# Filling and draining of a software-pipelined graph convolution and LSTM kernel, reordered across VectorE, ScalarE and GpSimd

**Trace summary.** One profiled execution on the slowest core, in us unless ns is written; L12 is line 12 of the kernel. 1 busy time (PEld: TensorE's weight loads), 2 busy tenths in 40 slices (PEclk: granted clock), 3 DMA queues, 4 the chain that ended last, 5 costly groups with the idle time before them and its releaser, 6 DMA issues.

```text
span 458.4 us, 8788 instructions
## 1 busy us (share of the span) xinstructions
PE 409.1 (89%) x2317; PEld 332.6 (73%) x2317; DVE 336.8 (73%) x868; ACT 329.4 (72%) x627; POOL 244.2 (53%) x250
## 2 busy tenths in 40 slices
PE   1698999999879999999999999998599987869964
PEld 1477787887658888999999999998587753423343
DVE  4979999954267576677666676667888999856676
ACT  1359788888887776777677787776368877869544
POOL 2448666655566555565455565556878878300000
PEclk9979999999999999999999999999779999989989
DMA  8700000000000000000000000000000000000017
GB/s 272 314 1 0 1 0 0 0 0 1 1 0 0 0 2 1 0 0 1 1 1 0 0 2 1 1 2 0 1 1 1 1 1 0 0 0 1 0 49 318
DMA packets 3626, 11.20 MB, mean 24 GB/s; under 512 B 785, under 2 KB 1169, under 8 KB 3217
## 3 DMA queue, kind: packets, MB, share of 16 engines
q1 hardware_dynamic: 3600, 10.90, 6.3%
HBM read 6.71 MB, written 4.19 MB: 24 GB/s over the span
## 4 chain that ended last, share of the span: by engine, by line
PE 43%; DVE 20%; issue 18%; POOL 7%; ACT 7%; DVEq 2%; DMA 1%; POOLq 1%; SPq 0%; ACTq 0%
PE ps L903 12%; PE ps L905 12%; PE ps L904 12%; PE ps L897 4%; DVE st L619 3%; DVE gates L761 2%; POOL h_lo L413 2%; DVE c L645 2%; DVE X L825 2%; DVE st L844 2%; POOL rstd L386 2%; PE ps L1014 1%; ACT h_hi L556 1%; ACT gates L495 1%; POOL gates L445 1%
## 5 line engine op out<-in xcount | busy, mean ns | idle before, releaser
L495 ACT ACTIVATE gates<-ps,lstm_bias 128x512 f32<-128x512 f32 (+2 forms) x264 | 140.3, 567 | 39.5 <-PE ps L905 35.0
L761 DVE TENSOR_TENSOR gates<-gates 128x336 f32<-128x336 f32 (+2 forms) x72 | 51.9, 721 | 57.4 <-ACT gates L510 57.4
L903 PE MATMUL ps<-h_hi,w_hi 128*128 (+3 forms) x264 | 86.6, 328 | 3.5 <-ACT gates L495 3.4
L903 PE MATMUL ps<-rec_hi,w_hi 128*128 (+3 forms) x240 | 80.8, 337 | 4.7 <-DVE rec_lo L717 4.6
L904 PE MATMUL ps<-h_lo,w_hi 128*128 (+3 forms) x264 | 84.1, 319 | 0.0
L905 PE MATMUL ps<-h_hi,w_lo 128*128 (+3 forms) x264 | 84.0, 318 | 0.0
L905 PE MATMUL ps<-rec_hi,w_lo 128*128 (+3 forms) x240 | 79.5, 331 | 0.0
L904 PE MATMUL ps<-rec_lo,w_hi 128*128 (+3 forms) x240 | 79.2, 330 | 0.0
L438 POOL TENSOR_TENSOR rec_lo<-gates,rec_hi 128x256 f32 (+5 forms) x48 | 44.6, 929 | 39.9 <-DVE rec_hi L765 39.9
L903 PEld LDWEIGHTS ps<-h_hi,w_hi 128*128 128x128 f32 x264 | 50.6, 191 | 9.4 <-POOL h_lo L413 2.5
L903 PEld LDWEIGHTS ps<-rec_hi,w_hi 128*128 128x128 f32 x240 | 45.7, 190 | 10.2 <-issue 4.4
(11 more groups left out here) (100 smaller groups left out, 794.0 us busy)
## 6 DMA issues: line engine op xcount, KB each, us to landing
out<-X SPq DMA_DIRECT2D x6, 512.0 KB, 2.7
X<-x SPq DMA_DIRECT2D x2, 1024.0 KB, 13.8
c<-lstm_w SPq DMA_DIRECT2D x1, 1792.0 KB, 10.2
X<-x SPq DMA_DIRECT2D x3, 512.0 KB, 7.0
out<-X SPq DMA_DIRECT2D x4, 256.0 KB, 2.0
X<-x SPq DMA_DIRECT2D x2, 256.0 KB, 3.9
graph_sb<-graph SPq DMA_DIRECT2D x1, 256.0 KB, 2.9
lin_sb<-lin_w SPq DMA_DIRECT2D x2, 128.0 KB, 13.2
```

The lines of the kernel that those rows point to most:

```text
L495: nc.scalar.activation(dst, ps[:, k_bank, 0:n], func, bias=bias).then_inc(done, 1)
L761: nc.vector.tensor_tensor(gates[:, q, O_, 0:n], gates[:, q, O_, 0:n], gates[:, q, G_, 0:n], ALU.mult).then_inc(hid_ready, 1)
L903: nc.tensor.matmul(out_at, w_hi[:, m, w], hi, start=start, stop=False)
```

**Old kernel.**

- median of 3 runs: 460.06 us (458.83 to 462.72)
- profiled execution: 460.17 us, its span 458.4 us
- busy in the span: PE 409.1 us (89%), PEld 332.6, DVE 336.8 (73%), ACT 329.4 (72%), POOL 244.2 (53%)
- chain that ended last: PE 43%, DVE 20%, issue 18%, POOL 7%, ACT 7%
- 0 to 12 us: PE busy 2.15 us, DVE 6.07, ACT 1.91, POOL 3.19
- 12 to 24 us: PE 7.19, DVE 11.62, ACT 4.49, POOL 6.49
- 50 to 86 us: PE 34.89, DVE 35.56, ACT 29.48, POOL 23.87
- 86 to 104 us: PE 17.93, DVE 12.42, ACT 15.27, POOL 11.11
- 104 to 120 us: PE 14.01, DVE 6.62, ACT 14.00, POOL 9.14

**Task.**

```python
h = maximum(layernorm(x), 0)
h = relu(einsum('ts,bsh->bth', adj, h @ Wg0 + bg0))
h = relu(einsum('ts,bsh->bth', adj, h @ Wg1 + bg1))
for p in 1..4:                     # windows of p nodes
    wins = h[:, :nw * p].reshape(B * nw, p, H)
    last = lstm_last(Wih[p-1], Whh[p-1], bih[p-1], bhh[p-1], wins)   # zero initial state, p steps
    h = h.at[:, arange(nw) * p + p - 1].set(last)
x = x + h
h = maximum(layernorm(x), 0)
A_norm = adj + eye;  deg = rows + columns - diagonal;  A_hat = A_norm * deg**-.5 * deg**-.5
h = relu(batchnorm(einsum('nm,bmd->bnd', A_hat, h) @ W1.T + b1))
x = x + batchnorm(h @ W2.T + b2)
```

**Change tried.**

- GpSimd's gate product and its h_lo subtraction of an iteration wait for the statistics that VectorE hands over right after it has normalised a tile, and the power -1/2 of the tile after it comes behind them, one tile further ahead than before.
- ScalarE normalises tiles 0, 1 and 2 straight from X, with scale and bias, in place of VectorE's normalising followed by ScalarE's ReLU.
- Two weights (0 and 6) are split in iterations 2 and 3, the other five in iterations 14 to 18, with their high parts copied by VectorE. Degrees and the scaled graph are made in iterations 14 to 18.
- The second convolution writes its PSUM bank by node and batch, so that the copy to h_hi and the subtraction to h_lo are flat; in iterations 16 to 20 VectorE makes h_hi.
- The graph is loaded after the second tile, its biases have a semaphore of their own and are first used after the first aggregation; a first sigmoid is run at the start.

```diff
@@ -29,6 +29,10 @@
...
 EPS = 1e-5
+W_EARLY, W_LATE = (0, 6), (1, 2, 3, 4, 5)
+W_ORDER = W_EARLY + W_LATE
+W_AT = (2, 3, 14, 15, 16, 17, 18)
+DIRECT = 3
 I_, F_, G_, O_ = range(4)
...
@@ -149,7 +153,7 @@
...
         gates = sb("gates", [P, 2, 4, TC])
-        cell1, hid1 = gates[:, 1, F_, :], c[:, 3, :]
+        cell1, hid1 = gates[:, 1, F_, :], c[:, W_EARLY[-1], :]
         f_in = sb("f_in", [P, TB, P])
...
@@ -176,6 +180,7 @@
...
         mhalf = sb("mhalf", [P, TB])
+        first_sigmoid = sb("first_sigmoid", [P, 1])
         deg3 = sb("deg3", [P, 4])
...
@@ -195,6 +200,7 @@
         graph_loaded = sem("graph_loaded")
+        gcn_b_loaded = sem("gcn_b_loaded")
         x_dma = [sem(f"x_dma{k}") for k in range(7)]
...
@@ -260,6 +266,10 @@
...
+        def chunk_of(t):
+            return next(k for k in range(len(X_CHUNKS)) if t < sum(X_CHUNKS[:k + 1]))
...
@@ -275,6 +285,14 @@
...
+        def by_batch(a):
+            return a.rearrange("p (t b) -> p b t", b=TB)
+        def flat_tile(h, t):
+            return h[:, ds(t, 1), :, :].rearrange("p a t b -> p (a t b)")
...
@@ -292,9 +310,10 @@
-            for i in range(n_stages):
-                body(i, 0, i)
-            with engine.Fori(n_stages, NT) as i:
+            peeled = max(n_stages, lead)
+            for i in range(peeled):
+                body(i, 0, min(i, n_stages - 1))
+            with engine.Fori(peeled, NT) as i:
                 body(i, 0, n_stages - 1)
...
@@ -348,19 +367,19 @@
...
                 t += n
-                if k == 0:
+                if k == 1:
                     sp.dma_start(graph_sb[:], graph).then_inc(graph_loaded, 16)
-                    sp.dma_start(gcn_b_sb[:], gcn_b.partition_broadcast(P)).then_inc(graph_loaded, 16)
+                    sp.dma_start(gcn_b_sb[:], gcn_b.partition_broadcast(P)).then_inc(gcn_b_loaded, 16)
                 if k == 3:
...
                     sp.dma_start(lstm_b_sb[:], lstm_b).then_inc(lstm_loaded, 16)
+            for k, n in enumerate(X_CHUNKS):
+                sp.wait_ge(x_dma[k], 16)
+                sp.sem_inc(x_ready, n)
             sp.dma_start(lin1_sb[:], lin1_w).then_inc(lin_loaded, 16)
...
             sp.dma_start(vec2_sb[:], vec2).then_inc(lin_loaded, 16)
-            for k, n in enumerate(X_CHUNKS):
-                sp.wait_ge(x_dma[k], 16)
-                sp.sem_inc(x_ready, n)
...
@@ -379,26 +398,36 @@
...
-            def layernorm_rstd(n, used):
+            def layernorm_rstd(n):
                 pool.wait_ge(ln_stats, n + 1)
-                at_least(pool, used, n)
+                if isinstance(n, int) and n <= DIRECT:
+                    at_least(pool, f_ready, n)
+                else:
+                    pool.wait_ge(xn_ready, n - DIRECT)
+                rstd_and_shift(n)
+            def rstd_and_shift(n):
...
-            def weights_lo(m):
-                pool.wait_ge(w_hi_ready, m + 1)
+            def weights_lo(k):
+                m = W_ORDER[k]
+                pool.wait_ge(w_hi_ready, k + 1)
                 nc.gpsimd.tensor_tensor(w_lo[:, m, :], w_raw[:, m, :], w_hi[:, m, :].bitcast(f32),
...
-            layernorm_rstd(0, xn_ready)
+            layernorm_rstd(0)
+            layernorm_rstd(1)
             def convolutions(i, first, last):
-                if first == 0 and not (isinstance(i, int) and i + 1 >= NT):
-                    layernorm_rstd(i + 1, xn_ready)
-                if isinstance(i, int) and i == 2:
+                statistics_ahead = first == 0 and not (isinstance(i, int) and i + 2 >= NT)
+                if statistics_ahead:
+                    pool.wait_ge(ln_stats, i + 3)
+                if isinstance(i, int) and i == NT - 1:
                     pool.wait_ge(deg_ready, 1)
...
@@ -410,18 +439,17 @@
...
                     pool.wait_ge(hid_hi_ready, t + 1)
-                    nc.gpsimd.tensor_tensor(tile_by_batch(h_lo, t),
-                                            hid1.rearrange("p (b t) -> p b t", b=TB),
-                                            tile_by_batch(h_hi, t).bitcast(f32),
+                    nc.gpsimd.tensor_tensor(flat_tile(h_lo, t), hid1, flat_tile(h_hi, t).bitcast(f32),
                                             ALU.subtract).then_inc(hid_lo_ready, 1)
-                if isinstance(i, int) and 2 <= i <= 5:
-                    for m in range(2 * i - 4, min(2 * i - 2, 7)):
-                        weights_lo(m)
+                if statistics_ahead:
+                    layernorm_rstd(i + 2)
+                if isinstance(i, int) and i in W_AT:
+                    weights_lo(W_AT.index(i))
             for i in range(6):
                 convolutions(i, 0, i)
-            with pool.Fori(6, NT - 1) as i:
+            with pool.Fori(6, NT - 2) as i:
                 convolutions(i, 0, 5)
-            for i in range(NT - 1, NT + 5):
+            for i in range(NT - 2, NT + 5):
                 convolutions(i, max(0, i - NT + 1), 5)
@@ -466,7 +494,9 @@
...
                 if first <= 1 <= last:
-                    layernorm_rstd(NT + n - 1, f_ready)
+                    pool.wait_ge(ln_stats, NT + n)
+                    pool.wait_ge(f_ready, NT + n - 1)
+                    rstd_and_shift(NT + n - 1)
             gather(0, 0)
...
@@ -477,15 +507,19 @@
...
         def _(act):
-            def weights_hi(m):
-                if m == 0:
+            act.wait_ge(mhalf_ready, 1)
+            nc.scalar.activation(first_sigmoid[:], mhalf[:, 0:1], ACT.Sigmoid)
+            def weights_hi(k):
+                m = W_ORDER[k]
+                if k == 0:
                     act.wait_ge(lstm_loaded, 32)
...
                 act.wait_ge(ln_ready, n + 1)
-                act.wait_ge(agg_done, n)
+                at_least(act, agg_done, n)
                 for b in range(TB):
...
@@ -498,7 +532,10 @@
...
             def relu_in(t):
-                act.wait_ge(xn_ready, t + 1)
+                if isinstance(t, int) and t < DIRECT:
+                    normalise(X[:, t:t + 1, :], t)
+                    return
+                act.wait_ge(xn_ready, t + 1 - DIRECT)
                 at_least(act, agg_done, t)
...
@@ -529,8 +566,6 @@
...
                     t = i - 5
-                    if isinstance(i, int) and i == 5:
-                        act.wait_ge(ahatT_ready, 1)
                     act.wait_ge(c_ready, t + 1)
...
@@ -550,14 +585,12 @@
...
                     lstm_gates(first_job(), 0)
-                if last >= 5:
+                if last >= 5 and first == 0:
                     t = i - 5
                     act.wait_ge(hid_ready, t + 1)
-                    nc.scalar.activation(tile_by_batch(h_hi, t), hid1.rearrange("p (b t) -> p b t", b=TB),
-                                         ACT.Copy).then_inc(hid_hi_ready, 1)
-                if isinstance(i, int) and 2 <= i <= 5:
-                    for m in range(2 * i - 4, min(2 * i - 2, 7)):
-                        weights_hi(m)
+                    nc.scalar.activation(flat_tile(h_hi, t), hid1, ACT.Copy).then_inc(hid_hi_ready, 1)
+                if isinstance(i, int) and i in W_AT[:len(W_EARLY)]:
+                    weights_hi(W_AT.index(i))
             skewed_loop(act, convolutions, 6)
...
@@ -653,17 +686,12 @@
...
             variance(1)
-            normalise(0)
             hand_over(1)
-            dve.wait_ge(row_bias_done, 1)
-            nc.vector.tensor_copy(row_bias[:], ps[:, 7, 0:P])
-            nc.vector.tensor_scalar(neg_row_bias, ps[:, 7, 0:P], -1.0, None, ALU.mult).then_inc(row_bias_ready, 1)
-            dve.wait_ge(row_bias_ready, 1)
-            dve.wait_ge(x_ready, 3)
+            dve.wait_ge(x_dma[chunk_of(2)], 16)
...
-                dve.wait_ge(graph_loaded, 32)
+                dve.wait_ge(graph_loaded, 16)
                 dve.wait_ge(ident_ready, 2)
...
@@ -686,7 +714,7 @@
...
                     dve.wait_ge(scaledT_done, 1)
-                    nc.vector.tensor_scalar(ahatT[:], ps[:, 7, 0:P], dinv[:, 0:1], None, ALU.mult
+                    nc.vector.tensor_scalar(ahatT[:], ps[:, 0, 0:P], dinv[:, 0:1], None, ALU.mult
                                             ).then_inc(ahatT_ready, 1)
...
@@ -694,7 +722,7 @@
...
                 if isinstance(i, int) and i == 5:
-                    dve.wait_ge(w_ready, 4)
+                    dve.wait_ge(w_ready, len(W_EARLY))
                 if isinstance(i, int) and i == 3:
...
@@ -705,9 +733,15 @@
...
                     nc.vector.tensor_tensor(hid1, gates[:, 1, O_, :], tanh1(t), ALU.mult).then_inc(hid_ready, 1)
+                if last >= 5 and first > 0:
+                    dve.wait_ge(hid_ready, i - 5 + 1)
+                    nc.vector.tensor_copy(flat_tile(h_hi, i - 5), hid1).then_inc(hid_hi_ready, 1)
                 if first == 0 and not (isinstance(i, int) and i + 3 >= NT):
-                    dve.wait_ge(x_ready, i + 4)
-                if first == 0 and not (isinstance(i, int) and i + 1 >= NT):
+                    if isinstance(i, int):
```

(46 more changed lines are left out.)

**Forecast.** VectorE was taken to bound the filling and long steady iterations, with TensorE nearly full behind and bounding after the change. Gains of 8 + 4 + 1 = 13 us from 460 gave 447 us, range 442 to 452.5.

**Effect.** Change in run time: -2.6%.

The changed kernel takes 447.68 us (447.19 to 449.38, 4 runs) where the kernel before took 459.44 us (458.16 to 462.72, 4 runs). The ratio is 0.974, 95% interval 0.970 to 0.979. The profiled executions have spans of 445.7 us and 458.4 us, 12.7 us apart.

The account below looks back on a forecast made before the run.

Parts of the forecast that it names:

- Filling: Stretch up to the first gate product: it would come at 22.5 us instead of 30.40, a gain of 8 us.
- The first reason: Before the first gate product: ScalarE normalises the first tiles about 2.5 us earlier, part of the 8 us.
- The second reason: Before the first gate product: degrees gone, one or two of four weight splits left, part of the 8 us.
- Steady iterations: Twelve iterations up to 102.99 us: VectorE's bound of 6.1 us each gives way to 5.75, a gain of 4 us.
- GpSimd's new chain: In each steady iteration: product, subtraction, power, shift, then normalising, nearly as long as TensorE's 5.6 to 5.9 us; 5.75 taken.
- Draining: From 102.99 to 119.22 us: flat h_lo and VectorE's h_hi shorten the hidden-state round, five weights and degrees enter; gain 1 us.
- the point from which all is the same: First product of the two-step LSTM at 119.22 us: what it gains was to reach the end one for one.
- The feared strided writes: Second convolution's strided PSUM writes: eight matmuls taking twice as long cost 14 us over 16 tiles; with late weights, 462 us.

**Why the prediction was right, and which of its terms were off.**

**The main cause.** The gain of 11.8 us is lost whole when one wait is taken out. With the wait, GpSimd's products start after VectorE has normalised a tile and handed its statistics over, so that in the steady iterations VectorE's normalising and its additions on SBUF no longer meet GpSimd's operations on 512 columns. Without it the changed kernel took 459.1 us, as much as the kernel before (459.4 us). Its filling stayed short, but the twelve iterations between the first gate product and that of iteration 16 took 77.7 us, against 68.0 with the wait and 72.6 in the kernel before. So the wait does two things: it takes away the collision of the kernel before, and it keeps off a second one, which the flat layout brings. It makes only part of the gain by itself: put alone into the kernel before, it gave 3.1 us (456.0 us). The rest needs the other parts beside it: without the flat layout the changed kernel took 452.5 us, with weights and degrees back in the filling 451.7 us. With the flat layout alone the kernel before got slower, 466.1 us. The parts do not add up one by one, because each decides whether another one's operations meet.

**What the two engines do to each other.** In the kernel before, four normalising operations that ran beside GpSimd's product took 2.1 us; after the change they take 1.11 us. An addition of 4 elements with both operands in SBUF took 1.24 us instead of 0.15 when a GpSimd subtraction had started 0.06 us ahead of it. VectorE's operations with one operand in PSUM took 0.68 us with GpSimd busy or not, and its statistics (one SBUF operand) 0.86 us for four in either case. The Trainium skill, page "SBUF — State Buffer", section "Who interferes with whom", says that a VectorE instruction in a 2-port mode, or with two SBUF inputs against a GpSimd instruction that reads SBUF, shares a pair of ports with GpSimd, and that whichever starts second is blocked until the first is through. The held-up addition agrees: in the changed kernel without the wait it ended at 69.04 us and the subtraction at 69.02. The normalising agrees if its operations run in a 2-port mode, which no row names. What does not agree is GpSimd's power on 4 elements, which takes 1.01 us and reads SBUF: VectorE's additions that start inside it are not held up, and the measurement decides. In a steady iteration of the changed kernel:

```profile
65.30 1.01 POOL L412 TENSOR_TENSOR rstd<-var_eps,mhalf 128x4 f32<-128x4 f32 x1
...
65.72 0.17 DVE L658 TENSOR_TENSOR half<-st 128x4 f32<-128x4 f32 x1
```

**Filling: 8 us predicted, 5.15 measured.** The prediction had the first gate product (the first product of the LSTM of window 1, which ends the filling) go from 30.4 us to 22.5, because ScalarE would normalise the first tiles 2.5 us sooner and the degrees and most weight splits would be gone. It came at 25.25 us.

The first reason failed. TensorE's first tile did start 2.2 us sooner (8.48 us against 10.65), but with VectorE normalising the first tiles it started at 8.68 us, the gate product came at 25.84 us and the kernel took 448.0 us, the same. The trace points to the order of the loads: in the kernel before VectorE's statistics of the second tile stand ahead of its first normalising and waited for the load until 7.42 us, in the changed kernel they started at 5.11. The kernel before, and then the kernel after:

```profile
7.42 0.87 DVE L619 BATCH_NORM_STATS2 st<-X 128x6 f32<-128x128 f32 x4 [2.27 <-DMA X<-x]
```

```profile
5.11 0.86 DVE L652 BATCH_NORM_STATS2 st<-X 128x6 f32<-128x128 f32 x4
```

The head start was then lost. VectorE took up the third tile at 10.51 us before and at 10.45 us after, where it had stood idle for 3.45 us until that tile had landed, which no reordering of the engines changes.

The second reason held. In the kernel before the degrees kept VectorE from 16.43 to 18.20 us, and two additions of 4 elements took 1.06 and 1.23 us beside a weight split instead of 0.16, 3.7 us together. TensorE's first block of the second convolution started at 23.80 us before and at 20.55 us after, which is 3.25 us of the 5.15. With weights and degrees put back, the first gate product came at 27.37 us and two of the iterations behind it took 7.0 and 6.1 us instead of 5.6, so that iteration 16 was 3.5 us later; the clock had a part in the first of these numbers, as it fell to 0.50 from 22 to 25 us there.

The other 1.9 us lie between that block and the gate product, 6.60 us before and 4.70 after, and there TensorE's clock differs. In the kernel before TensorE stood idle for 4.1 us up to 23.8 us, and from there to 30.4 us its granted clock was 0.54, the lower of its levels (1.2 GHz) nearly all the time; in the changed kernel it stood idle for 1.95 us up to 20.55 us, and the clock was 1.00 from there on. The kernel before, by stretch:

```profile
23.80:30.40 6.60, 6.60 (x27) 5.57 (x28) 5.69 (x24) 1.63 (x3) 3.61 (x5) 0.54 0.00 0
```

The four blocks of work in it took 3.5 us in a steady iteration at full clock (0.89, 0.89, 0.86 and 0.89 us), so TensorE's own work was about 3 us longer there; how much of that reached the gate product is not shown. Nor is it a sure part of the gain, as each kernel was profiled once: with the old layout the clock had a mean of 0.88 in the filling, and the first gate product came 1.4 us later than the changed kernel's for a change that does not touch the filling's waits.

**Steady iterations: 4 us predicted, 4.6 measured.** The prediction said that VectorE bounded at 6.1 us, that TensorE would bound behind it at 5.6 to 5.9, and took 5.75. Eleven iterations took 61.66 us, 5.61 each, with TensorE busy for all of it. The 6.1 us were a mean of unlike iterations: in the kernel before the three in which weights were still split took 5.80, 7.08 and 6.19 us, and the eight behind them 6.0 each. So the eight gained 3.1 us and the first three 2.3, of which a part belongs to the weight splits that left them and not to normalising. The twelfth gave back 0.7: it took 6.35 us, as the degrees were put there, and an addition of theirs beside a weight split took 1.41 us. The prediction also said that GpSimd's new chain was nearly as long. It was closer than that: with the subtraction at 1.57 us instead of 1.29 this chain does bound, at 5.87 us, in the changed kernel with the old layout and likewise (5.86 us) in the kernel before with the wait alone. So the flat layout, which the prediction counted only in the draining, is what lets the iteration reach TensorE's limit.

**Draining: 1 us predicted, 0.04 measured.** The prediction expected the flat h_lo and VectorE's h_hi to shorten the round through the hidden state, and this step failed. From iteration 16 to 19 the gate products took 14.02 us before and 14.02 after, and 14.00 with the weights elsewhere; up to the first product of the two-step LSTM it was 16.23 us before and 16.19 after. The round that bounds there is another: gate products and the second convolution on TensorE, then ScalarE's high part, VectorE's low part, and the next gate products. The kernel after, by time, one such round:

```profile
102.61 0.50 PE L947 MATMUL ps<-rec_hi,w_hi 128*128 128x512 f32 x1 [0.41 <-DVE rec_lo L751]
...
104.81 1.05 PE L941 MATMUL ps<-graph_sb,u 128*128 128x128 f32 x8
...
105.90 0.60 ACT L585 ACTIVATE rec_hi<-ps 128x512 fp32r<-128x512 f32 x1
...
106.53 0.69 DVE L751 SCALAR_TENSOR_TENSOR rec_lo<-ps,rec_hi 128x512 fp32r<-128x512 f32 x1 [1.21 <-ACT rec_hi L585]
...
107.28 0.50 PE L947 MATMUL ps<-rec_hi,w_hi 128*128 128x512 f32 x1 [1.41 <-DVE rec_lo L751]
```

**Two terms that the prediction did not have.** It took the first product of the two-step LSTM for the point from which all is the same. It is not: from that product to the first hidden state of the LSTM it took 7.5 us before and 5.8 after, a gain of 1.7 us. ScalarE used to make the last h_hi copies (1.14 us each) between the LSTM's gates; VectorE makes them now, and the same interval was 5.8 us with the old layout and VectorE's copies, 6.3 us with the flat layout and ScalarE's. Behind that the same code took 331.7 us before and 330.5 after. In all eight kernels it lay between 330.0 and 331.7 us, whatever the change, so this 1.2 us can't be put down to the change. The terms are 5.15 + 4.58 + 0.04 + 1.7 + 1.2 = 12.7 us, the difference of the spans. That the sum of 13 came out so close is luck: a filling forecast 2.9 us too high and a draining 1 us too high stood against iterations 0.6 us too low and 2.9 us that were not forecast.

**The feared strided writes cost nothing.** The strongest way to the other side was that the second convolution writes PSUM with a step of four elements and would take twice as long, 14 us in all. It did not. In a steady iteration the block behind its eight matmuls started 0.88 us after them before (63.71 and 64.59 us) and 0.89 us after the change (61.03 and 61.92 us), and the matmuls have a median of 275 ns in both. The Trainium skill, page "SBUF — State Buffer", section "Door 1: The DMA port swizzle", says of PSUM that "any non-contiguous PSUM access pattern significantly slows down matmuls". With matmuls twice as long, as the prediction priced it, the kernel would have ended near 462 us; for these fp32 matmuls of 128 columns, written with a step of 16 bytes, the measurement differs, and it decides.

**What stays open.** What the order of the loads, the early sigmoid and the power one tile further ahead carry was not tried by itself. The early sigmoid takes a table load of 1.28 us on ScalarE from 31.71 us, ahead of the first gates, to 0.74 us; the iteration in which it stood took 5.80 us before and 5.59 after. The flat layout's worth of 4.8 us in the changed kernel holds about 1.4 us of filling that the clock, and not the layout, may have made.

**What to carry to other kernels.**

When VectorE and GpSimd share a stage, list for every GpSimd operation which VectorE operations can start beside it, and count the small ones with two SBUF operands too: an operation of 0.15 us on the critical engine took 1.24 us when it started just behind a GpSimd operation on 512 columns, and no longer than alone beside one on 4. Placing GpSimd's work with a wait behind the last such operation, beside VectorE's PSUM work, was worth more here than any other part of the change, and a shortening made without it moved one operation onto another and cost 6 us. Price a shared loop by every engine's round, not by VectorE's and TensorE's alone: 0.28 us more in one subtraction of GpSimd took the bound away from TensorE.

**What the runs showed of the hardware that was not expected.**

- A VectorE addition of 128 x 4 elements went from 0.15 us to 1.24 us when a GpSimd subtraction of 128 x 512 had started 0.06 us ahead of it. Beside GpSimd's power on 128 x 4 elements, 1.01 us long, such additions took 0.15 to 0.18 us.
- GpSimd's subtraction took 1.55 us with h_lo and h_hi stepped by 16 bytes and 1.29 us flat; ScalarE's copy took 1.14 us stepped and 0.62 to 0.65 us flat; TensorE's fp32 matmuls of 128 columns took 275 ns whether they wrote PSUM in a row or with a step of 16 bytes.
- Early in the filling blocks of eight matmuls took 2.0 to 2.1 us, twice the 1.05 of a steady iteration, under a granted clock of 1.00 in the clock column: up to 13.1 us in the changed kernel, and up to 20.6 us with VectorE normalising the first tiles.
- VectorE's copy of a high part, 128 x 512 in f32, took 0.42 us where GpSimd was idle when it started, and up to 1.03 us beside GpSimd's operations.
